# The edge-counting stage of a graph network, unrolled over 52 groups, rewritten as loops of two groups a turn on four engines

**Profiler page.** The page is one execution under the profiler, slowest core; times in us unless marked ns, Lnnn a source line. Parts: engine busy times, 40 slices in busy tenths (PEclk is TensorE's granted clock), DMA queues, the critical chain, the costliest instruction groups (busy, mean ns, idle before and its releaser), DMA issues. The chain is left out here.

```text
span 2747.8 us, 47863 instructions
## 1 busy us (share of the span) xinstructions
PE 1934.0 (70%) x11350; PEld 1052.7 (38%) x11352; DVE 1858.8 (68%) x4115; ACT 1458.4 (53%) x2545; POOL 1689.0 (61%) x1309
## 2 busy tenths in 40 slices
PE   5466666667999999999988536666667365666665
PEld 3233333335666666666666421111111111111122
DVE  4544444435777777777766668888886688888874
ACT  1133333334445444444434218787878277777784
POOL 7588400004777777777777418777778177777774
PEclk7555555558999999999977658887778778877777
DMA  2255444443333333333333521112222202222000
GB/s 57 79 209 207 188 168 168 171 177 107 95 92 94 93 92 93 93 93 93 93 89 88 178 116 43 52 74 84 84 84 84 84 1 84 84 84 84 0 0 12
DMA packets 95716, 265.82 MB, mean 97 GB/s; under 512 B 35823, under 2 KB 59791, under 8 KB 87167
## 3 DMA queue, kind: packets, MB, share of 16 engines
q1 hardware_dynamic: 67486, 206.99, 20.2%
q0 software_dynamic: 28128, 57.66, 8.1%
HBM read 176.68 MB, written 87.86 MB: 96 GB/s over the span
## 5 line engine op out<-in xcount | busy, mean ns | idle before, releaser
L487 POOL DMA_INDIRECT edge_mem<-table,edge_mem x832 | 863.6, 1038 | 609.0 <-DVEq L887 342.2
L528 POOL TENSOR_TENSOR node_mem<-node_mem 128x896 f32<-128x896 f32 x350 | 727.0, 2089 | 197.1 <-ACT node_mem L614 141.2
L623 ACT ACTIVATE ps<-node_mem 128x448 f32<-128x448 f32 x700 | 435.8, 623 | 166.2 <-POOL node_mem L528 92.0
L1028 DVE SCALAR_TENSOR_TENSOR node_mem<-ps,edge_mem 128x448 f32<-128x448 f32 x700 | 407.9, 616 | 164.9 <-ACT ps L623 107.4
L614 ACT ACTIVATE node_mem<-node_mem 128x448 f32<-128x448 f32 x700 | 457.8, 655 | 0.0
L1298 PE MATMUL ps<-node_mem 128*64 128x448 f32 x700 | 296.5, 724 | 170.1 <-DVE node_mem L1028 130.7
L1003 DVE SCALAR_TENSOR_TENSOR ps<-edge_mem,node_mem,ps 128x448 f32<-128x448 f32 x672 | 415.2, 679 | 0.0
L1298 PE MATMUL ps<-node_mem,x 128*64 128x448 f32 x700 | 281.3, 684 | 175.3 <-DVE node_mem L1028 135.3
L1181 PE MATMUL ps<-node_mem 128*128 128x100 bf16 x1612 | 255.4, 273 | 156.8 <-issue 152.3
L1208 PE MATMUL ps<-edge_mem,node_mem 128*128 x2496 | 314.1, 204 | 64.6 <-PEq L1201 42.3
L560 ACT COPY edge_mem<-ps 128x400 f32<-128x400 f32 x416 | 169.9, 530 | 339.1 <-PE ps L1181 339.1
(11 more groups left out here) (218 smaller groups left out, 2178.2 us busy)
## 6 DMA issues: line engine op xcount, KB each, us to landing
c_dram<-edge_mem SPq DMA_DIRECT2D x52, 1600.0 KB
edge_mem<-c_dram SPq DMA_DIRECT2D x14, 5600.0 KB, 15.8
node_mem<-ds_dram SPq DMA_DIRECT2D x104, 256.0 KB
node_mem<-attrs SPq DMA_DIRECT2D x836, 12.0 KB
edge_mem<-table,edge_mem POOLq DMA_INDIRECT x832
table<-edge_mem SPq DMA_DIRECT2D x5, 320.0 KB, 3.9
x<-x SPq DMA_DIRECT2D x1, 768.0 KB
out<-edge_mem SPq DMA_DIRECT2D x1, 768.0 KB
```

Source lines behind the costliest of these rows:

```text
L487: g.indirect_dma_start(ring[:, i % RING, :], None, table, bass.IndirectOffsetOnAxis(src_e[:, i:i + 1], 0)).then_inc(g_sem[q % 4], 16)
L528: g.tensor_tensor(t_s[:, k % 3, :, :], t_s[:, k % 3, :, :], n_s[:, bb % 2, :, :], ALU.subtract).then_inc(sub_done, 1)
L623: a.activation(e_ps(k)[:, h, :], t_s[:, k % 3, h, :], ACT.Exp, bias=as02[:, h, hi:hi + 1], scale=0.8).then_inc(exp_done, 1)
L1028: v.scalar_tensor_tensor(by_win(p_s[:, k % 2, h, :]), by_win(e_ps(k)[:, h, :]), BIG, cblk[bb % NS3][:, :, hi, :], ALU.min, ALU.mult).then_ ...
```

**Old kernel.**

| | before |
|---|---|
| time, median of 3 | 2746.9 us |
| the profiled execution: time, span | 2749.66 us, 2747.8 us |
| busy share: TensorE, VectorE, ScalarE, GpSimd | 70%, 68%, 53%, 61% |
| granted TensorE clock, 150 to 600 us | 0.50 |
| TensorE busy in 300 to 350 us | 30.03 of 50 us |
| VectorE, ScalarE busy in 300 to 350 us | 21.00, 16.33 of 50 us |
| time of DMA engines in use, 300 to 350 us | 0.46 |

**Computes.**

```python
x = layernorm(x + L0(x, ...))          # edge attention, weights from two small MLPs per edge, summed per destination
x = layernorm(x + L1(x, src, dst))     # two GAT layers over the same edges, plus a self loop per node

def gat_layer(x, src, dst, W, a_s, a_d, b, concat):
    h = (x @ W).reshape(N, H, C)
    logits = leaky_relu(alpha_s[src] + alpha_d[dst], 0.2)
    e = exp(logits - segment_max(logits, dst)[dst])
    out = segment_sum(h[src] * (e / segment_sum(e, dst)[dst])[:, :, None], dst)
```

**Patch.** The 52 groups are written as loops on SyncE, ScalarE, VectorE and TensorE, each with two groups a turn. A wait is followed by an instruction of the waiter that takes the semaphore down again, so that the same code can run in every turn; two sets of names (`chain_o`, `chain_c`) make an engine wait for its own last instruction before it signals. ScalarE's leave to overwrite a staging tile now comes from SyncE (`stage_free`). VectorE's `carry_on` waits for all eight copies of its group, where it waited for the first one and those of the group before, and group 0 gets a carry of zeros. One-hot buffers are named by `SLOTS` (32) in place of `HALF` (32).

```diff
                              kv_rows[:, i * TG:(i + 1) * TG, :]).then_inc(rows_written, 16)
+            def store_counts(g, n, first=False):
+                sp.wait_ge(cnt_carried, 1)
+                sp.sem_inc(cnt_carried, -1)
+                if not first:
+                    sp.wait_ge(cnt_stored, 16)
+                    sp.sem_inc(cnt_stored, -16)
+                sp.sem_inc(stage_free, 1)
+                to, = load_regs(ET.SP, to_row, g, 1, CPITCH - GCOLS)
+                sp.dma_start(c_dram[:, ds(to, GCOLS)], stage_c[:, n, :]).then_inc(cnt_stored, 16)
+
             sp.wait_ge(tables_made, 1)
-            for g in range(NGR):
-                sp.wait_ge(cnt_out, 8 * (g + 1))
-                sp.wait_ge(cnt_carried, g + 1)
-                if g:
-                    sp.wait_ge(cnt_stored, 16 * g)
-                to, = load_regs(ET.SP, to_row, g, 1, CPITCH - GCOLS)
-                sp.dma_start(c_dram[:, ds(to, GCOLS)], stage_c[:, g % 2, :]).then_inc(cnt_stored, 16)
+            for n in range(2):
+                store_counts(n, n, n == 0)
+            with sp.Fori(1, NGR // 2) as it:
+                for n in range(2):
+                    store_counts(it * 2 + n, n)
             def load_attrs(gb, chunks):
                 sp.wait_ge(at_free, 1)
...
                         load_attrs(gb, cs[gb * G:gb * G + G])
             load_attrs(0, load_regs(ET.SP, c_row, NI, G, NIP - 1))
-            sp.wait_ge(cnt_stored, 16 * NGR)
+            sp.wait_ge(cnt_stored, 16)
             sp.wait_ge(nodes_start, 1)
             for bb in range(2 * NBLK):
                 b = bb % NBLK
...
             for n, dst in enumerate((key_e, lo_e)):
                 act.wait_ge(keys_mm, n + 1)
                 a.copy(dst[:], ps[:, 0:NPOS].unsqueeze(2).to_broadcast([P, NPOS, 2])).then_inc(keys_out, 1)
-            for gr in range(NGR):
-                act.wait_ge(hot_used, UNITS * (gr + 1))
-                if gr:
-                    act.wait_ge(cnt_carried, gr)
-                if gr >= 2:
-                    act.wait_ge(cnt_stored, 16 * (gr - 1))
-                for b in range(8):
-                    a.copy(stage_c[:, gr % 2, b * PER_BANK * VW:(b + 1) * PER_BANK * VW].rearrange("p (n c) -> p n c", c=VW),
-                           ps[:, b * BANK:(b + 1) * BANK].rearrange("p (n c) -> p n c", c=PITCH)[:, :, 0:VW]
-                           ).then_inc(cnt_out, 1)
+            act.sem_inc(stage_free, 1)
+            with act.Fori(0, NGR // 2) as it:
+                for n in range(2):
+                    act.wait_ge(items_in, 1)
+                    act.sem_inc(items_in, -1)
+                    act.wait_ge(stage_free, 1)
+                    act.sem_inc(stage_free, -1)
+                    for b in range(8):
+                        a.copy(stage_c[:, n, b * PER_BANK * VW:(b + 1) * PER_BANK * VW].rearrange("p (n c) -> p n c", c=VW),
+                               ps[:, b * BANK:(b + 1) * BANK].rearrange("p (n c) -> p n c", c=PITCH)[:, :, 0:VW]
+                               ).then_inc(bank_out if b < 7 else chain_o, 1)
+                    act.wait_ge(chain_o, 1)
+                    act.sem_inc(chain_o, -1)
+                    act.sem_inc(bank_out, 1)
+                    act.sem_inc(cnt_out, 1)
             def sqrt_var(n):
                 act.wait_ge(var_ready, n)
...
             dve.sem_inc(ring_free, RG - EARLY // G)
             dve.wait_ge(bfrow_out, 16 * KB)
-            def carry_on(gr):
-                at = load_regs(ET.DVE, carry_row, gr, 1, (SLOTS - 1) * VW)[0] if gr else None
-                dve.wait_ge(cnt_out, 8 * gr + 1)
-                first = stage_c[:, gr % 2, 0:VW]
-                if gr:
-                    dve.wait_ge(cnt_carried, gr)
-                    dve.wait_ge(cnt_out, 8 * gr)
-                    v.tensor_tensor(first, first, stage_c[:, (gr - 1) % 2, ds(at, VW)], ALU.add).then_inc(cnt_carried, 1)
-                else:
-                    dve.sem_inc(cnt_carried, 1)
-
-            for u in range(UNITS * NGR):
-                if u >= 2:
-                    dve.wait_ge(hot_used, u - 1)
-                pairs = lambda t: t.rearrange("p j (n d) -> p j n d", d=2)
+
+            pairs = lambda t: t.rearrange("p j (n d) -> p j n d", d=2)
+
+            def hots(g, n):
+                dve.wait_ge(hot_free, 1)
+                dve.sem_inc(hot_free, -1)
                 for n0, n1, e in ((0, P, lo_e), (P, P + VW, key_e)):
-                    shape = [P, HALF, (n1 - n0) // 2, 2]
-                    last = v.tensor_tensor(pairs(oh_c[u % 2][:, :, n0:n1]),
+                    shape = [P, SLOTS, (n1 - n0) // 2, 2]
+                    last = v.tensor_tensor(pairs(oh_c[n][:, :, n0:n1]),
                                            pairs(iota_b[:, 0:n1 - n0].unsqueeze(1)).to_broadcast(shape),
-                                           e[:, u * HALF:(u + 1) * HALF, :].unsqueeze(2).to_broadcast(shape), ALU.is_equal)
+                                           e[:, ds(g * SLOTS, SLOTS), :].unsqueeze(2).to_broadcast(shape), ALU.is_equal)
                 last.then_inc(hot_ready, 1)
-                if u % UNITS == UNITS - 1 and u >= UNITS:
-                    carry_on(u // UNITS - 1)
-            carry_on(NGR - 1)
-            dve.wait_ge(hot_used, UNITS * NGR)
+
+
+            def carry_on(g, n):
+                at, = load_regs(ET.DVE, carry_row, g, 1, (SLOTS - 1) * VW)
+                dve.wait_ge(cnt_out, 1)
+                dve.sem_inc(cnt_out, -1)
+                first = stage_c[:, n, 0:VW]
+                v.tensor_tensor(first, first, stage_c[:, 1 - n, ds(at, VW)], ALU.add).then_inc(chain_c, 1)
+                dve.wait_ge(chain_c, 1)
+                dve.sem_inc(chain_c, -1)
+                dve.sem_inc(cnt_carried, 1)
+
+            link(v.memset(stage_c[:, 1, 0:VW], 0.0))
+            dve.sem_inc(hot_free, 2)
+            hots(0, 0)
+            with dve.Fori(0, NGR // 2 - 1) as it:
+                for n in range(2):
+                    hots(it * 2 + n + 1, 1 - n)
+                    carry_on(it * 2 + n, n)
+            hots(NGR - 1, 1)
+            carry_on(NGR - 2, 0)
+            carry_on(NGR - 1, 1)
+            dve.wait_ge(hot_free, 2)
             dve.sem_inc(parts_ready, 1)
-
             def step0(gi, slot, j, make=None, finish=True, chain_on=True):
                 b = WQ + (j % 2) * BANK
...
             zero(8)
             pe.wait_ge(tables_made, 1)
-            for gr in range(NGR):
+            pe.sem_inc(bank_out, 8)
+
+
+            def count(g, n):
                 for i in range(GI):
-                    u = UNITS * gr + i // HALF
                     if i % 8 == 0:
-                        at = load_regs(ET.PE, off_row, gr * SLOTS + i, min(8, GI - i), (SLOTS - 1) * PITCH)
-                    if i % HALF == 0:
-                        pe.wait_ge(hot_ready, u + 1)
+                        at = load_regs(ET.PE, off_row, g * SLOTS + i, min(8, GI - i), (SLOTS - 1) * PITCH)
+                    if i == 0:
+                        pe.wait_ge(hot_ready, 1)
+                        pe.sem_inc(hot_ready, -1)
                     if i == 0 or (i + 1) % PER_BANK == 0:
                         b = (i + 1) // PER_BANK
-                        if gr:
-                            pe.wait_ge(cnt_out, 8 * (gr - 1) + b + 1)
+                        pe.wait_ge(bank_out, 1)
+                        pe.sem_inc(bank_out, -1)
                         t.matmul(ps[:, b * BANK:b * BANK + VW], zeros_bf[0:1, 0:P], zeros_bf[0:1, 0:VW],
                                  start=True, stop=False, skip_group_check=True)
-                    last = t.matmul(ps[:, ds(at[i % 8], VW)], oh_c[u % 2][:, i % HALF, 0:P],
-                                    oh_c[u % 2][:, i % HALF, P:P + VW], start=False, stop=True, skip_group_check=True)
-                    if i % HALF == HALF - 1:
-                        last.then_inc(hot_used, 1)
-                last.then_inc(hot_used, 1)
-            pe.wait_ge(cnt_out, 8 * NGR)
+                    last = t.matmul(ps[:, ds(at[i % 8], VW)], oh_c[n][:, i, 0:P], oh_c[n][:, i, P:P + VW],
+                                    start=False, stop=True, skip_group_check=True)
+                last.then_inc(items_in, 1)
+                pe.sem_inc(hot_free, 1)
+
+            with pe.Fori(0, NGR // 2) as it:
+                for n in range(2):
+                    count(it * 2 + n, n)
+            pe.wait_ge(bank_out, 8)
             pe.wait_ge(parts_ready, 1)
             def hidden(gb):
```

More of the change, by code:

```diff
@@ L48 @@
 KC = NPOS // P
-HALF = 32
-UNITS = SLOTS // HALF
 GCOLS = SLOTS * VW
@@ L60 @@
 NS3 = 3
-assert NPOS % P == 0 and NBLK * DB >= N and NBLK * BLKC <= CPITCH
+assert NPOS % P == 0 and NGR % 2 == 0 and NBLK * DB >= N and NBLK * BLKC <= CPITCH
 def gnn(nc, x, src_rows, dst_rows, ew_rows, attrs, w_rad1, b_rad1, w_rad2, b_rad2, w_sph1, b_sph1, w_sph2, b_sph2,
@@ L148, in gnn @@
         bc_s, o = cut(node_mem, o, [P, 2, 8 * P], bf16)
```

(11 more changed lines are left out.)

**After the run.** The kernel now needs 2.6% more time.

The changed kernel takes 2819.9 us (2819.16 to 2824.17) against 2747.29 us: a ratio of 1.0265, 95% interval 1.025 to 1.028. It is 72.6 us slower where about 25 us was forecast.

What follows compares the result with a forecast made beforehand. The prediction took TensorE and ScalarE's first copy to bound the counting stage at 9.73 us a group. Added semaphores, addresses and branches, 52 x 0.3 + 26 x 0.4 = 26 us, on 2747.29 us gave 2772 us, range 2743 to 2815.

Steps and rivals of the forecast that it cites:

- the cycle of TensorE and ScalarE's first copy: Counting stage: TensorE fills eight banks, ScalarE copies the first, TensorE opens its next group; 9.73 us a group, 52 groups.
- slack on VectorE and ScalarE: Counting stage: in a 9.73 us turn VectorE's comparisons take 4.0 us and ScalarE's copies 3.3 us, so both have time left.
- semaphores and addresses: Each counting group: semaphore waits taken down and addresses worked out from the loop counter add an estimated 0.3 us.
- the edge layer's loop: The one loop TensorE already ran: 0.69 us at the worst of four steps, branch and semaphores together.
- The branch: End of each two-group turn in the counting stage: branch back adds 0.4 us, partly hidden behind the first copy.
- The later carry: VectorE's carry waits for all eight copies, about 2.7 us later; its 4.0 us of comparisons still end before TensorE's next group.
- The stop of 3 us in each group: TensorE stands still about 3.1 us where offsets are read seven instead of eight at a time; expected to stay.
- The strongest other side: New address arithmetic ends each group's 3 us stop: up to 152 us back, near 2595 us; any gain over 0.2% given 0.18.

**Why the prediction failed.**

**The main cause: TensorE's own instruction queue paces this stage, and the change puts ten more semaphore instructions a group and a loop into it.** Everything of a group that is not a read of offsets went from 4.41 us to 6.08 us: 1.1 us for the ten semaphore instructions (5.51 us with ten such steps added to the kernel before, 5.53 us in the changed kernel with its loops undone), 0.55 us for addresses and the branch back. 52 x 1.67 is 87 us; about 13 us came back because the offset reads got shorter by 0.25 us a group, and 72.6 us were measured. With the eight takedowns of a group (semaphore instructions, one behind each wait for a bank) replaced by one, and the loops, the late carry and all else left as changed, the kernel took 2749.9 us against 2819.9 us.

**What bounds the stage: right for the kernel before, not for the changed one.** The forecast named the cycle of TensorE and ScalarE's first copy, with slack on VectorE and ScalarE, and added the new work to it. The slack held: both kept the length of their work and waited longer. In the kernel before TensorE's queue did wait for that copy, 0.34 us a group. In the changed kernel it no longer does: the queue goes from one group into the next without a wait, and ScalarE's first copy is off the path. Within the cycle the forecast saw no busy time added, but the queue was nearly full already: each counting matmul has a register instruction of its own there, 0.115 us each, 31 of them 3.6 of the 4.41 us. In the kernel before the queue began a read of offsets 0.70 us before the last matmul ahead of it ended, which hid all but 0.04 us of the read; in the changed kernel it begins 0.27 us before, and 0.48 us show.

**The term that was mis-sized, and the step that failed: semaphores and addresses.** The forecast put 0.3 us a group on both. In the queue ten semaphore instructions are 1.5 us and the addresses 0.39 us; 0.47 us of that took the place of the wait for ScalarE's copy. Seven fewer took 1.05 us off, 0.15 us each, which is also their distance in the queue. The trace reports 51 ns for one. The Trainium skill, page "Perfetto Trace Analysis", section "Sequencer-only Instruction (DRAIN, etc)", says that the profiler reports only the execution of such an instruction and not the wait and the push around it; 0.15 us a step against 0.051 us reported is in line with that. The estimate leaned on the edge layer's loop, where a stop of TensorE of at most 0.69 us showed for a branch, a read of registers and three semaphore instructions. In the trace that branch begins 1.3 us before the matmuls ahead of the stop end (two of 512 columns, 1.08 us together, and twelve of 64), so most of it is hidden there; here the matmuls are too short to hide it.

**The branch: about right.** The forecast had 0.4 us a turn, about 10 us; the queue shows 0.5 us a turn. Loops undone on all engines gave back 18 us, reads at fixed addresses alone 13 us: the rest fell by 0.55 us a group, but the reads grew by 0.27 us.

**The later carry: said to be hidden.** VectorE's comparisons do hide it, but it moves the store: the store was issued 4.9 us after the start of the copies in place of 3.7 us. Alone, in the kernel before, it made the kernel faster (2723.4 us). In the change it seems to take a gain away; that is read from the starts of the reads and not shown by a run. Ten semaphore steps in the kernel before bring TensorE's fourth read of offsets in a group 1.2 us later into a store that has not moved, the read falls from 3.41 to 2.59 us, and the cost is only 18 us. In the changed kernel the store is later as well, the read meets it early again (3.16 us; 3.43 us with the loops undone), and nearly the full price shows. With the early carry put back in the changed kernel the time stayed at 2818.6 us, but the store began only 0.23 us earlier, so that run does not settle it.

**The stop of 3 us in each group, ahead of the matmul with the first of the last seven offsets: it stayed, as forecast, but the reason given was half of it.** The forecast put it down to reading seven offsets in place of eight. With eight the kernel took 2663.6 us, 83 us less, and the read 1.78 us, three times the 0.59 us of a read that meets no store. So the count matters, and what is left of the stop is put down to the store. The strongest other side, that the new addresses end the stop, did not happen.

What stays open is why a read gets long under the store, and why seven offsets suffer more than eight. The runs show when it happens, not how.

**What to carry to other kernels.**

Where an engine's instructions are as short as its queue's steps (0.115 us from one step to the next here, for matmuls of 100 columns), count every semaphore, address and branch instruction as time of that engine, and take their price from a stretch that is bound in the same way. In a loop, let waits count up within a turn and take the semaphore down once. Before moving a transfer, look at what reads registers from SBUF while it runs: a delay that is harmless by itself can set the length of a read elsewhere.

**What the runs showed of the hardware that was not expected.**

- A read of seven or eight offsets from SBUF into TensorE's registers took 0.59 us away from the store, SyncE's read of one value 0.27 us. Seven, while a store of 1.6 MB runs at 410 GB/s, took about 3.4 us when the read began 0.2 to 0.3 us after the store's first packet, 3.2 us at 0.67, 3.0 us at 0.97 and 2.6 us at 1.44 us; with a start of 0.6 us ahead of the store it took 1.9 us in the groups of the run with one takedown.
- Eight offsets in one read took 1.78 us under the same store, about half of seven.
- One semaphore instruction takes 0.15 us of TensorE's queue, from its start to the next one's, and is reported as 0.051 us. Seven fewer shortened the group by 1.05 us; ten more lengthened it by 1.1 us and not 1.5 us, because part of them stood where the queue had waited before.
- A register instruction for the address of one matmul takes 0.115 us of the queue: 31 of them were 3.6 us of a group of 9.6 us.
- Moving VectorE's carry 2.7 us later, with nothing else changed, made the kernel 23 us faster: the store was issued 0.46 us later, and the read beside it took 3.0 in place of 3.4 us.
